# Values' matmuls of two key tiles in one stretch, and four shared PSUM banks for maxima tiles and turns

## The diff under test

`attn_v` of two steps is issued together: in every even step, in front of gap 3 (or at the end of the step, where the first of the two is its unit's first key tile), instead of one per step in front of gap 2. So exponentials of the step before are used one step after they are made, and those of two steps before two steps after. Up to the end of the attention the bank of the turns (7) joins the three of the maxima tiles, and maxima tiles and turns go through the four in the order in which TensorE issues them; each waits for the reader of the one that had its bank before.

```diff
--- before.py
+++ after.py
@@ -218,10 +218,37 @@
 TURN = {x: n for n, x in enumerate(TURNS)}
 TAIL_TURN = sum(1 for b in TASKS[:NSTEP + LAG] for x in b if x[0] in CONSUMER)
 TAIL_BANKS = (7, 0, 1, 2, 3, 4, 5)
+ROUND = (SRING, SRING + 1, SRING + 2, 7)
+
+
+def round_of_banks():
+
+    first = ITEMS_BEFORE[AHEAD] + EARLY
+    items, turns, follows, user = {}, {}, {}, {}
+    for i in range(first):
+        items[i] = ROUND[i % SRING]
+        follows["item", i] = user.get(items[i])
+        user[items[i]] = ("item", i)
+    order = []
+    for b in range(NSTEP + LAG):
+        order += [("item", i) for gap in WOVEN[b] for i in gap] if b < NSTEP else []
+        order += [("turn" if b <= max_step(UNITS - 1) else "last", TURN[x]) for x in TASKS[b] if x[0] in CONSUMER]
+    for n, (kind, i) in enumerate(order):
+        bank = 7 if kind == "last" else ROUND[n % len(ROUND)]
+        if kind == "item":
+            items[i] = bank
+        else:
+            kind, turns[i] = "turn", bank
+        follows[kind, i] = user.get(bank)
+        user[bank] = (kind, i)
+    return items, turns, follows
+
+
+ITEM_BANK, TURN_BANK, FOLLOWS = round_of_banks()
 
 
 def bank_of(n):
-    return 7 if n < TAIL_TURN else TAIL_BANKS[(n - TAIL_TURN) % len(TAIL_BANKS)]
+    return TURN_BANK[n] if n < TAIL_TURN else TAIL_BANKS[(n - TAIL_TURN) % len(TAIL_BANKS)]
 
 
 def emptied(n):
@@ -428,9 +455,19 @@
         def turn_bank(task):
             return BANKS[bank_of(TURN[task])]
 
+        def wait_for_reader(eng, user):
+
+            if user and user[0] == "item":
+                eng.wait_ge(sc_used, user[1] + 1)
+            if user and user[0] == "turn":
+                eng.wait_ge(empty[CONSUMER[TURNS[user[1]][0]]], emptied(user[1]))
+
         def take_bank(eng, task):
 
             n = TURN[task]
+            if n < TAIL_TURN:
+                wait_for_reader(eng, FOLLOWS["turn", n])
+                return
             before = [m for m in range(n) if bank_of(m) == bank_of(n)]
             if before:
                 eng.wait_ge(empty[CONSUMER[TURNS[before[-1]][0]]], emptied(before[-1]))
@@ -803,12 +840,12 @@
                 dve.wait_ge(sc_made, i + 1)
                 dst = part_max[u % 2][:, qt * HG + h, c:c + 1]
                 if c < super_of(u):
-                    nc.vector.tensor_reduce(dst, sc[i % SRING][:, :], AX.X, ALU.max).then_inc(sc_used, 1)
+                    nc.vector.tensor_reduce(dst, BANKS[ITEM_BANK[i]][:, :], AX.X, ALU.max).then_inc(sc_used, 1)
                 else:
                     w = (qt + 1) * P
                     if i >= 2:
                         dve.wait_ge(sc_used, i - 1)
-                    nc.vector.tensor_tensor_reduce(unused[i % 2][:, 0:w], sc[i % SRING][:, 0:w], causal[:, QUERIES - w:QUERIES], 1.0, 3 * BIG,
+                    nc.vector.tensor_tensor_reduce(unused[i % 2][:, 0:w], BANKS[ITEM_BANK[i]][:, 0:w], causal[:, QUERIES - w:QUERIES], 1.0, 3 * BIG,
                                                    ALU.add, ALU.max, dst).then_inc(sc_used, 1)
 
             def max_rows(u):
@@ -1095,10 +1132,9 @@
                     pe.wait_ge(kq_first[u], 16 * 2 * PARTS)
                 if i == ITEMS_BEFORE[u] and s and u == s * GROUPS:
                     pe.wait_ge(kq_in[s], 16 * 2 * PARTS)
-                if i >= SRING:
-                    pe.wait_ge(sc_used, i - SRING + 1)
+                wait_for_reader(pe, FOLLOWS["item", i])
                 w = QUERIES if c < s else (qt + 1) * P
-                nc.tensor.matmul(sc[i % SRING][:, 0:w], qT[s % 2][0:MROW, head, qt * P:(qt + 1) * P],
+                nc.tensor.matmul(BANKS[ITEM_BANK[i]][:, 0:w], qT[s % 2][0:MROW, head, qt * P:(qt + 1) * P],
                                  kT[0:MROW, head, c * QUERIES:c * QUERIES + w], start=True, stop=True).then_inc(sc_made, 1)
 
             def turn_max(u, bank):
@@ -1243,18 +1279,20 @@
 
             for b in range(LAST + 1):
                 gaps = WOVEN[b] if b < NSTEP else ((), (), (), ())
-                due = b - LAG if LAG <= b < NSTEP + LAG else None
-
-                early = due is not None and b < NSTEP and STEPS[due][1] > 0
+                due = (b - 2, b - 1) if b % 2 == 0 and 2 <= b <= NSTEP else ()
+
+                early = due and b < NSTEP and STEPS[due[0]][1] > 0
                 for gap in range(4):
-                    if early and gap == 2:
-                        attn_v(due)
+                    if early and gap == 3:
+                        for d in due:
+                            attn_v(d)
                     for i in gaps[gap]:
                         scores_for_max(i)
                     if b < NSTEP:
                         scores(b, gap)
-                if due is not None and not early:
-                    attn_v(due)
+                if due and not early:
+                    for d in due:
+                        attn_v(d)
                 if b == NSTEP + LAG:
                     pe.wait_ge(exp_done, HG * NSTEP)
                 for t in TASKS[b]:
```

## The computation

```python
attn = jnp.einsum('bhql,bkl->bhqk', q_lat, c_kv) / sqrt(hs)
attn = jnp.where(causal[None, None], attn, -jnp.inf)
attn = jax.nn.softmax(attn, axis=-1)
y_lat = jnp.einsum('bhqk,bkl->bhql', attn, c_kv)
y = jnp.einsum('bhql,hld->bqhd', y_lat, v_eff).reshape(B, T, C)
...
h = jax.nn.relu(jnp.einsum('egch,ehf->egcf', expert_in, wi))
expert_out = jnp.einsum('egcf,efh->egch', h, wo)
y = jnp.einsum('gtec,egch->gth', combine, expert_out)
```

## The kernel as it stood

| what | value |
|---|---|
| time, median of 3 runs | 585.12 us (584.89 to 587.71) |
| span of the profiled execution | 584.7 us |
| TensorE matmuls (PE) | 528.2 us busy, 90% |
| VectorE (DVE) | 440.8 us busy, 75% |
| ScalarE (ACT) | 353.2 us busy, 60% |
| two 128x512 exponentials (L671) in a row | 1.08 us |
| maxima of a 128x512 tile (L806), x384 | 254.0 us, 685 ns each |
| values' matmuls (L1138), x1280 | 147.4 us, 533 ns each |
| 60 to 120 us: PE, DVE, ACT busy | 56.17, 55.38, 34.94 us |

### One profiled run, no edit

How to read it: one execution, slowest core, us unless ns; L and a number is a source line. 1 busy time by engine, 2 the same in 40 slices (tenths; PEclk the granted TensorE clock), 3 DMA queues, 4 the chain that set the end, 5 groups by cost and what they waited for, 6 DMA issues and landing times.

```text
span 584.7 us, 10273 instructions
## 1 busy us (share of the span) xinstructions
PE 528.2 (90%) x3459; PEld 216.1 (37%) x3459; DVE 440.8 (75%) x1299; ACT 353.2 (60%) x727; POOL 63.1 (11%) x64
## 2 busy tenths in 40 slices
PE   4966999898999998899999999989999999988991
PEld 2522333232432332323345433423223222234890
DVE  3695999887988988788768769888888880537615
ACT  0613555656667765566755657666776778954233
POOL 9400000000000000064000017200000000000041
PEclk9966999999999999999999999999999999998996
DMA  3489893300000210011000004300000000100024
GB/s 88 118 217 188 211 244 112 84 2 2 1 2 2 56 27 2 2 40 56 2 2 12 0 19 50 19 2 1 1 1 2 1 2 1 29 11 0 10 36 50
DMA packets 25793, 24.88 MB, mean 43 GB/s; under 512 B 2826, under 2 KB 23052, under 8 KB 25740
## 3 DMA queue, kind: packets, MB, share of 16 engines
q1 hardware_dynamic: 21660, 20.42, 14.6%
q0 software_dynamic: 1280, 2.62, 3.7%
q10 hardware_dynamic: 2800, 1.18, 0.8%
HBM read 16.81 MB, written 7.28 MB: 41 GB/s over the span
## 4 chain that ended last, share of the span: by engine, by line
issue 51%; PE 33%; DVE 8%; DMA 3%; POOL 2%; ACT 1%; ACTq 0%; SPq 0%; POOLq 0%; DVEq 0%
PE ring L1101 10%; PE acc L1138 9%; PE ring L1121 7%; DVE unused L811 2%; DVE part_max L806 2%; DMA qT<-maxT 2%; PE ms L1241 1%; PE ms L1235 1%; POOL back L601 1%; PE ring L1125 1%; DMA back<-exp_out,slot_out 1%; DMA wo<-in_L_attn_W_dkv 1%; POOL res L611 1%; PE ring L1080 1%; PE ms L1179 0%
## 5 line engine op out<-in xcount | busy, mean ns | idle before, releaser
L671 ACT ACTIVATE probs<-ring 128x512 f32<-128x512 f32 (+3 forms) x560 | 270.4, 536 | 142.8 <-PE ring L1125 80.7
L806 DVE TENSOR_REDUCE part_max<-ring 128x1 f32<-128x512 f32 x384 | 254.0, 685 | 41.7 <-PE ring L1101 38.8
L1101 PE MATMUL ring<-kT,qT 126*128 126x512 bf16 (+3 forms) x640 | 221.4, 359 | 11.4 <-DVE part_max L811 5.2
L1121 PE MATMUL ring<-qT,kT 128*128 128x512 bf16 (+3 forms) x640 | 214.3, 351 | 6.7 <-DMA qT<-maxT 4.9
L1138 PE MATMUL acc<-probs,v 128*9 128x512 f32 (+3 forms) x1280 | 147.4, 533 | 0.9 <-ACT yT L682 0.9
L811 DVE CUSTOM_DVE_ANT_0 unused<-ring,causal 128x128 bf16<-128x128 f32 (+3 forms) x256 | 120.0, 483 | 19.9 <-PE ring L1101 18.4
L1101 PEld LDWEIGHTS ring<-kT,qT 126*128 126x128 bf16 x640 | 61.8, 98 | 182.6 <-DVE part_max L806 103.8
L1121 PEld LDWEIGHTS ring<-qT,kT 128*128 128x128 bf16 x640 | 61.7, 98 | 47.3 <-ACT probs L669 15.7
L1125 PE MATMUL ring<-later,ident 128*128 128x128 bf16 x256 | 55.0, 219 | 0.0
L1138 PEld LDWEIGHTS acc<-probs,v 128*9 128x9 f32 x1280 | 19.0, 88 | 50.7 <-issue 26.7
L669 ACT ACTIVATE probs<-ring 128x1024 f32<-128x1024 f32 (+3 forms) x40 | 33.2, 899 | 3.0 <-issue 1.8
(11 more groups left out here) (188 smaller groups left out, 340.0 us busy)
## 6 DMA issues: line engine op xcount, KB each, us to landing
kT<-parts_k SPq DMA_DIRECT2D x9, 384.0 KB
qT<-parts_q SPq DMA_DIRECT2D x9, 384.0 KB
wi<-in_L_ffn_wi SPq DMA_DIRECT2D x1, 2048.0 KB, 19.7
parts_k<-wi SPq DMA_DIRECT2D x3, 384.0 KB, 4.6
parts_q<-wi SPq DMA_DIRECT2D x3, 384.0 KB, 5.8
kT<-parts_k SPq DMA_DIRECT2D x12, 96.0 KB
qT<-parts_q SPq DMA_DIRECT2D x12, 96.0 KB
x<-in_L_attn_x ACTq DMA_DIRECT2D x4, 256.0 KB, 4.2
```

Of the source, the lines that this page charges most:

```text
L671: nc.scalar.activation(probs[:, at, 0:width], ring[:, bank, 0:width], ACT.Exp).then_inc(exp_done, 1)
L806: nc.vector.tensor_reduce(dst, sc[i % SRING][:, :], AX.X, ALU.max).then_inc(sc_used, 1)
L1101: nc.tensor.matmul(sc[i % SRING][:, 0:w], qT[s % 2][0:MROW, head, qt * P:(qt + 1) * P], kT[0:MROW, head, c * QUERIES:c * QUERIES + w], sta ...
L1121: ins = nc.tensor.matmul(bank[:, 0:QUERIES - off], kT[:, head, j * P:(j + 1) * P], qT[s % 2][:, head, off:QUERIES], start=True, stop=True, ...
```

## Forecast, written ahead of the run

TensorE was taken to bound the kernel where the change acts; 62 removed stretches at 0.2 us make 12 us, two thirds of that less about 1 us gives 7 us: 578 us predicted, range 571 to 588.

## Measured

Faster: a run takes 1.0% less time than it did.

The changed kernel takes 578.22 us (median of 4 runs, 577.58 to 579.63), the kernel before 585.25 us on the same chip: 7.0 us less, ratio 0.9898 with a 95% interval of 0.9864 to 0.9932. The profiled execution spans 577.9 us, against 584.7 us before.

The account below looks back on a forecast made before the run.

Parts of the forecast that it names:

- The waits that the four shared banks remove are small, a few us at most.: Sharing four banks among maxima tiles and turns was claimed to remove only small waits, a few us at most.
- One stretch costs about 0.2 us besides its work.: In TensorE's queue, each stretch of values' matmuls between score matmuls was claimed to cost about 0.2 us in alternations.
- I take two thirds of the 12 us.: Whole kernel: two thirds of TensorE's estimated saving, less about 1 us for turns holding a maxima bank, giving 7 us.
- the 12 us: TensorE's estimated saving: some 62 removed stretches at 0.2 us each, before deductions.
- VectorE's share: Up to about 481 us, VectorE's 74.73 us of work was claimed to fall almost wholly into 81 us: over 90% full.
- eight pairs: About eight removed stretches in the opening were left out of the saving, because VectorE was called the fuller engine there.
- They give nothing: Ten removed stretches in the last 20 steps were claimed to give nothing, as ScalarE, busy 19.08 of 20 us, sets the pace.
- three tiles at hand: Three score banks were claimed to carry ScalarE about 1.6 us through a 1.85 us stretch, after which it must catch up.
- The way to the other side: Slower case: bunched scores make TensorE wait 0.3 us per pair for score and maxima banks each; 591 us; slower 0.15.
- 62 pairs: Removed stretches counted as saving time: 80, without ten in the last 20 steps and about eight in the opening.

## Looking back

### Why the time came as predicted, and for another reason

The prediction named 578 us and 7 us gained; 578.22 us and 7.0 us were measured. The number hides an error in both of its main terms.

**The main cause.** The faster time comes from the shared banks. With the banks alone, and the values' matmuls of each step in a stretch of their own as before, the kernel took 571.86 us against 584.27 us, 12.4 us faster. The double stretch (the values' matmuls of two steps issued together) takes about half of that away again: alone, with the old banks, it took 602.31 us, 18 us slower than the kernel before.

**"The waits that the four shared banks remove are small, a few us at most."** This step failed, and the prediction gave no row for it. Even the idle time that TensorE's matmuls show before maxima tiles and turns comes to 11 us between 120 and 500 us in the kernel before, 5.0 of them for turns alone. By the dates of the exponentials in the traces the banks are worth 15.5 us from the end of step 0 to step 140. What the rows hide is seen near 354 us: a wait of 0.22 us for VectorE shows next to no idle time on TensorE's matmuls, since the modelled duration of the matmul ahead of it covers nearly all of it; only the idle time of the weight load named it. That such waits make up all of the difference between 11 and 15.5 us was not summed up. With four banks but no more than three maxima tiles ahead of VectorE, 7.4 us of the 15.5 stayed: they belong to turns, which waited for each other's reader in one bank, and 6.7 of them fall into just the five steps in which TensorE had waited for a bank that ScalarE freed only after it had issued a DMA. The other 8.1 us belong to the fourth maxima tile. The Trainium skill, in "Perfetto Trace Analysis", section "Tensor Engine Instruction (MATMUL, LD_WEIGHTS)", says that the end of a matmul in a profile is estimated and not observed. This trace agrees: with four banks the next matmul started 0.06 us after the mask's matmul did, yet that one's record lasts 0.22 us in both traces and hides most of the distance of 0.28 us before. The same page of the Trainium skill, under "Optimization Strategy", says that a gap which keeps repeating can mean too few buffers for the next tile; here the 0.28 us stand again near 447 us, in the distances between starts and not in the idle time of the matmuls.

**"One stretch costs about 0.2 us besides its work."** Right in size, by the distances between starts. A double stretch takes 1.84 us where two single ones took 1.96, and one entry of 0.09 us into the scores falls away: 0.21 us for a pair of steps. With one maxima tile put inside 54 of the 80 double stretches the kernel took 586.78 us instead of 578.22, 0.16 us for each.
**"I take two thirds of the 12 us."** Failed: on top of four banks the double stretch does not bring 7 us but costs 3.4 us from the end of step 0 to step 140 (419.2 against 415.8 us). The prediction had the mechanism, a VectorE with little room, but priced it as a saving taken up in part and not as a loss. While the stretch of 1.84 us runs no maxima tile is made; they come bunched around it, and there are only four banks to hold them. With three banks the same double stretch costs 14.2 us, with four 3.4 us, and with four banks and a reduction of 290 instead of 683 ns it gains 7.9 us. So not even there did the 12 us arrive whole. VectorE's share was also named too high: in the kernel before it was busy 51.12 of the 60 us before 480 us (third busy time of the line), 85% and not over 90%, and that was full enough for bunched tiles to have to wait.

```profile
420.00:480.00 60.00, 59.47 (x367) 18.17 (x359) 51.12 (x111) 43.58 (x89) 0.00 (x0) 1.00 0.01 1
```

In the opening, where the prediction left out eight pairs because VectorE was the fuller engine, it was not: from 60 to 120 us TensorE was busy 56.17 us and VectorE 55.38.

**"They give nothing" (the pairs in the last 20 steps).** Failed: from step 141 to 159 they cost 4.8 us. There one exponential takes two score tiles, and the double stretch stands between the third and the fourth score of a step. At the place measured ScalarE had 1.46 us of work for a stretch of 1.84 us and was then idle for 0.85 us, and steps 141 to 159 take 39.8 instead of 35.0 us. With single stretches in these steps alone they take 34.7 us. That the cut pair does it, and not the length of the stretch, was not run by itself. The prediction noted that ScalarE runs out of work in a double stretch, with three tiles at hand, but applied it only to the steps before these, where TensorE is the fuller engine and ScalarE can catch up; here ScalarE sets the pace and cannot.

**The way to the other side.** The prediction's slower case, 0.6 us of waits per pair of steps, does not add up to its 591 us: 0.6 less the 0.2 saved is 25 us over 62 pairs, some 610 us. With the old banks the double stretch did end at 602.31 us; it was the shared banks that kept the whole change off that side.

**The sum.** By the traces: 15.5 us gained by the banks, 3.4 and 4.8 us lost by the double stretch, and 1.1 us gained up to the end of step 0 and 1.5 us lost in the rest, which the runs do not explain: 6.9 us, against a span that is 6.8 us shorter. The predicted 12 us less a third less 1 us met this by chance.

### What to carry to other kernels

Where TensorE's queue feeds other engines through a few PSUM banks, read the distances between starts and the idle time of the weight loads, not TensorE's idle time, and let everything that passes through banks share them in the order of issue: a bank kept for rare users makes them wait for one another's reader. Merging two stretches of one kind of matmul saved TensorE 0.2 us here, but while they run nothing else is made; it paid only where banks and consumers could bridge the longer stretch. Where a consumer takes tiles in twos, keep a long stretch from standing between the two: here that is argued from the order in the trace. When a change has two halves, price each alone: a right total says nothing about either. And where the dates of two traces are compared, subtract what already stands before the change can act: here that was up to 2.3 us.

### What the runs showed of the hardware

A change between the values' matmuls (four heads of 9 columns, fp32) and a full bf16 matmul cost about 0.1 us each way at a granted clock of 1.00 (0.97 less 0.88 us, and 1.96 less 1.84 us). An exponential of two full score tiles at once took 0.93 us (six in 5.58 us), two single ones 1.08 us. A bank that ScalarE released by a semaphore behind a DMA issue of 0.65 us stayed taken 0.78 us longer than its reader needed it (343.83 to 344.61 us).
